# Spreading a third list's sort over two aggregations of a graph kernel, and looping the last aggregation's VectorE tiles

**Trace summary.** The page is one execution under the profiler, slowest core; times in us unless marked ns, Lnnn a source line. Parts: engine busy times, 40 slices in busy tenths (PEclk is TensorE's granted clock), DMA queues, the critical chain, the costliest instruction groups (busy, mean ns, idle before and its releaser), DMA issues. The chain is left out here.

```text
span 9108.4 us, 54033 instructions
## 1 busy us (share of the span) xinstructions
PE 2224.8 (24%) x9111; PEld 1711.1 (19%) x9112; DVE 5599.1 (61%) x8832; ACT 1092.1 (12%) x2533; POOL 5252.2 (58%) x5411
## 2 busy tenths in 40 slices
PE   2113000000000002365585320000000000259994
PEld 1112000000000002244464220000000000236663
DVE  7766488888788866466553683766666665601112
ACT  1101000000000001122232110000000000012221
POOL 0015677777777766644477556777777777442221
PEclk6556555555555555677797665555555555579997
DMA  4043344333434474111322552444444445600004
GB/s 151 25 153 78 86 110 110 107 105 108 144 107 112 112 151 89 37 29 29 104 45 33 160 129 80 111 111 111 111 110 110 110 110 103 201 18 31 30 30 127
DMA packets 458151, 869.78 MB, mean 95 GB/s; under 512 B 175134, under 2 KB 294860, under 8 KB 448192
## 3 DMA queue, kind: packets, MB, share of 16 engines
q0 software_dynamic: 239536, 575.99, 25.4%
q1 hardware_dynamic: 167648, 182.04, 6.9%
q10 hardware_dynamic: 50788, 110.02, 3.6%
HBM read 693.35 MB, written 180.71 MB: 96 GB/s over the span
## 5 line engine op out<-in xcount | busy, mean ns | idle before, releaser
L914 POOL DMA_INDIRECT agg_ring<-table,agg_idx x4320 | 4201.9, 973 | 1711.0 <-issue 1303.8
L1053 DVE TENSOR_TENSOR agg_part<-agg_ring,agg_prob 128x2048 f32 x420 | 964.6, 2297 | 217.9 <-DVE agg_wide L1091 142.5
L1091 DVE TENSOR_TENSOR agg_wide<-agg_wide,agg_part 128x2048 f32<-128x2048 f32 x420 | 960.5, 2287 | 14.4
L1820 PE MATMUL dense_tp<-all_ident,dense_xn 128*128 128x128 f32 x100 | 23.9, 425 | 2350.3 <-DVEq L1735 2350.3
L2242 DVE TENSOR_TENSOR experts_h<-experts_sg,experts_hp 128x682 f32<-128x682 f32 x106 | 91.8, 866 | 778.9 <-ACT experts_sg L2225 778.9
L1442 PE MATMUL agg_hp<-agg_xt,agg_w 128*128 128x256 f32 x1600 | 436.4, 435 | 434.8 <-ACT agg_ht L1412 339.6
L2192 PE MATMUL experts_hp<-mixture_w,experts_xt 128*128 x1696 | 517.0, 457 | 0.6 <-ACT experts_xt L2221 0.6
L2163 POOL DMA_INDIRECT yc<-experts_ysb,experts_list x105 | 103.7, 987 | 684.1 <-DVE experts_ysb L2251 684.1
L1066 DVE TENSOR_TENSOR agg_score<-agg_el,agg_er 128x640 f32<-128x640 f32 (+1 forms) x98 | 64.9, 662 | 694.9 <-ACT agg_el L1157 621.7
L1820 PEld LDWEIGHTS dense_tp<-all_ident,dense_xn 128*128 128x128 f32 x100 | 20.0, 225 | 2351.9 <-issue 2318.5
L1442 PEld LDWEIGHTS agg_hp<-agg_xt,agg_w 128*128 128x128 f32 x1600 | 352.2, 223 | 507.5 <-ACT agg_ht L1412 352.5
(11 more groups left out here) (419 smaller groups left out, 6557.0 us busy)
## 6 DMA issues: line engine op xcount, KB each, us to landing
agg_ring<-table,agg_idx POOLq DMA_INDIRECT x4320, 2.8
y<-agg_ysb ACTq DMA_DIRECT2D x25, 1024.0 KB, 4.1
rank_y<-y SPq DMA_DIRECT2D x10, 2560.0 KB, 11.7
rank_x<-x SPq DMA_DIRECT2D x30, 640.0 KB, 7.0
copies<-first_sort_words SPq DMA_DIRECT2D x16, 1024.0 KB
copies<-last_sort_words ACTq DMA_DIRECT2D x16, 1024.0 KB, 24.2
x<-rank_x SPq DMA_DIRECT2D x20, 640.0 KB, 4.1
agg<-agg_res ACTq DMA_DIRECT2D x98, 128.0 KB, 2.1
```

Of the source, the lines that this page charges most:

```text
L914: pool.indirect_dma_start(out=self.ring[:, to:to + self.RW], out_offset=None, in_=self.table, in_offset=bass.IndirectOffsetOnAxis(ap=index ...
L1053: return dve.tensor_tensor(to[:, :].rearrange("p (j h c) -> p j h c", j=UNIT, h=H), ring[:, ds(st.at(at_u), UNIT * RW)].rearrange("p (j w) ...
L1091: dve.tensor_tensor(wide[:, :], wide[:, :], part[:, :], ALU.add).then_inc(widened, 1)
L1820: mm = pe.transpose(self.tp[:, at:at + P], xn[:, c:c + P], self.ident[:, :])
```

**Old kernel.**

| what | value |
|---|---|
| median of three runs | 9125.95 us |
| profiled execution | 9110.49 us, span 9108.4 us |
| VectorE (DVE) busy | 5599.1 us, 61% |
| GpSimd (POOL) busy | 5252.2 us, 58% |
| TensorE matmuls (PE) busy | 2224.8 us, 24% |
| ScalarE (ACT) busy | 1092.1 us, 12% |
| slot gathers, `agg_ring<-table,agg_idx` | 4320, 4201.9 us busy, 973 ns each |
| weighting in the large aggregations, `agg_part` 128x2048 | 420 of 2297 ns, 964.6 us |
| adding it, `agg_wide` 128x2048 | 420 of 2287 ns, 960.5 us |

**Reference program.**

```python
edge_index = jnp.stack([src, dst])     # 206,250 edges with their loops
x = x + _L0_gnn_ref(_layernorm(x), edge_index, ...)   # list 0: groups by dst, 8 heads x 32
x = x + _L0_ffn_ref(_layernorm(x)[None], ...)[0]      # list 1: 131,072 edges, 4 heads x 4; 4 experts
x = x + _L1_gnn_ref(_layernorm(x), edge_index, ...)   # list 2: groups by src, 4 heads x 64
x = x + _L1_ffn_ref(_layernorm(x)[None], ...)[0]      # 8 experts, top 2

# attention, in each of the three:
e = leaky_relu(e_left[src] + e_right[dst])
e_exp = exp(e - segment_max(e, dst)[dst])
alpha = e_exp / segment_sum(e_exp, dst)[dst]
out = segment_sum(Wh[src] * alpha, dst)
```

**Modification.**

`EARLY`, the number of list 2's sort steps in the first aggregation, goes from 56 to 112. These now lie behind tiles 17 to 48 and list 1's sort behind tiles 0 to 16. The remaining 81 steps lie in 22 shares in the small aggregation. The first aggregation's function, which the last one shares, writes VectorE's tiles 1 to 48 as a hardware loop where no sort is beside it, which is so in the last one; before, all tiles were unrolled.

```diff
-EARLY = 56
-SHARES = 12
+EARLY = 112
+SHARES = 22
...
-                    beside.vector(dve, t)
+                    if beside.parts:
+                        beside.vector(dve, t)
...
-                    if t:
+                    if not isinstance(t, int) or t:
                         dve.wait_ge(out_stored, t * 16)
...
-                for t in range(NT):
-                    tile(t)
+                tile(0)
+                if beside.parts:
+                    for t in range(1, NT):
+                        tile(t)
+                else:
+                    with dve.Fori(1, NT) as t:
+                        tile(t)
...
-                share = Beside([(sorts[1], 0, len(sorts[1].so.steps), 0, 33), (sorts[2], 0, EARLY, 33, NT)])
+                share = Beside([(sorts[1], 0, len(sorts[1].so.steps), 0, 17), (sorts[2], 0, EARLY, 17, NT)])
                 aggregate(nc, lists[0][0], 8, 32, tabs[0], infos[0], ells[0], outs[0], True, S, share)
```

**Predicted.** The prediction took VectorE to hold the small aggregation while it sorts, and GpSimd to pace the last one. It summed -210 us (small aggregation) and +115 us (first) to about -95 us, giving 9030 us, range 8975 to 9090.

**Effect.** Faster: a run takes 1.3% less time than it did.

The change made the kernel faster. The median of four runs is 9008.72 us (9001.1 to 9013.34) beside 9124.78 us for the kernel before in the same session. The ratio is 0.9872, with a 95% interval of 0.9855 to 0.9889: about 116 us less. 9030 us had been forecast, with 8975 to 9090 as the range.

What follows compares the result with a forecast made beforehand.

Steps and rivals of the forecast that it cites:

- The small aggregation, forecast -210 us: Small aggregation: VectorE holds it while it sorts; shorter sort shares per pair of tiles save 210 us net.
- the give-back: Small aggregation, later pairs: these run at GpSimd's pace and lose some 25 to 35 us of the saving.
- the 240 us of the twelve pairs: Small aggregation: a pair of tiles falls from 61 to about 41 us, so twelve pairs save 240 us.
- The first aggregation, forecast +115 us: First aggregation: 56 more steps are 155 us of VectorE, partly absorbed, nearly all landing on tiles 0 to 16; +115 us.
- the nothing that it had for the later tiles: First aggregation, tiles after 16: they keep nearly their sorting density, at which GpSimd ran in full, so no cost was counted.
- The slack of 30 to 45 us: First aggregation: VectorE's room, including its 46 us wait for the scores' input, absorbs only 30 to 45 us of added sorting.
- The loop: Last aggregation, at GpSimd's pace: a VectorE loop in place of unrolled tiles should cost nothing that shows.
- the sum of -95 us: Whole kernel: -210 us in the small aggregation and +115 us in the first make about -95 us.

**Why the forecast was right, and where its terms were off.**

**The main cause.** The small aggregation lost its wait for VectorE. Before, GpSimd waited 276.1 us there for VectorE to free places in the ring; after, 1.2 us. The stage went from 1423.0 to 1149.0 us. That pays for 161.9 us more in the first aggregation, and 116 us remain.

**The small aggregation, forecast -210 us, measured -274 us.** The mechanism was right: a pair of tiles costs VectorE 31 us and its share of the sort on top. The forecast let a pair fall from 61 to 41 us, so that twelve pairs save 240 us, and let the later pairs give back some 25 to 35 us. Read at the starts of the tiles' results, the stage up to the end of the twelfth pair went from 834.0 to 528.5 us, which is 305 us less. The rest of it went from 589.0 to 620.5 us, which gives back 31 us:

```profile
4524.66 0.18 DVE L1288 TENSOR_TENSOR agg_res<-agg_acc,agg_den 128x16 f32<-128x16 f32 x1
...
4381.09 0.17 DVE L1294 TENSOR_TENSOR agg_res<-agg_acc,agg_den 128x16 f32<-128x16 f32 x1
```

These are the results of tile 24 before and after. So the give-back was right, and the mis-sized term is the 240 us of the twelve pairs. Their length after the change was right too (41 us forecast, 40.6 us on average). What was too short is the pair before. It was counted as nine pairs in 550 us, 61 us each. From one tile's result to that of the second tile after it, the first eleven pairs take 55 to 67 us there (median 64), and the twelfth 100.4 us. The twelfth holds a stop that the forecast had not read: VectorE waits 31 us for exponentials while ScalarE issues 16 transfers of the sorted list.

```profile
4494.75 1.35 DVE L1269 TENSOR_TENSOR agg_weighted<-agg_chunk,agg_prob 128x1152 f32<-128x1152 f32 x1 [30.92 <-ACT agg_prob L1331]
```

The stage can be read without pairs as well. After the change its 864 gathers run from end to end in 1102.7 us, 1.276 us each, and before it they took 1375.9 us. The difference, 273.2 us, is the gain. With 53 steps in the stage and not 81 it stayed at 1152.8 us, so at that pace of the gathers it has no more to give.

**What was not seen in the small aggregation** is how the gain is shared. It was treated as the worth of moving and spreading together. Spreading the unchanged 137 steps over 22 shares, with nothing moved, took the stage to 1268.5 us and the kernel to 0.983 of its time, better than the change as a whole at 0.9872. Moving the steps and leaving the rest in 12 shares gave 1.0001. The first 28 steps out of a spread stage are worth 91.5 us, the next 28 only 28.0 us. Of the 91.5 us, 24.9 are the stop: with nothing moved and the 16 transfers issued in two lots of eight, the spread stage took 1243.6 us.

**The first aggregation, forecast +115 us, measured +161.9 us.** The forecast said that nearly all of the cost lands on tiles 0 to 16, whose sorting doubles, and that later tiles, at nearly their old density, lose nothing. The lengths below are read at the starts of the results of tiles 16, 32 and 48, from 986 us on. Beside each stands how long VectorE is busy with sort instructions in it. The third column is the kernel with only list 1's sort crowded into 17 tiles, and no step moved between the aggregations.

| tiles | before: us, sorting | crowded alone | after |
|---|---|---|---|
| 0 to 16 | 742.8, 117.7 | 861.8, 214.2 | 863.5, 214.3 |
| 17 to 32 | 715.8, 96.9 | 683.2, 76.1 | 755.5, 145.9 |
| 33 to 48 | 855.6, 145.7 | 850.6, 69.8 | 856.6, 115.5 |

GpSimd's gathers in these three parts (count, busy us, mean ns, and its idle time with what ended it), before the change:

```profile
L914 POOL DMA_INDIRECT agg_ring<-table,agg_idx x564 | 561.1, 995 | 204.1 <-issue 172.1 <-DVEq L1046 22.9 <-DVE agg_part L1053 9.1
L914 POOL DMA_INDIRECT agg_ring<-table,agg_idx x535 | 528.2, 987 | 188.1 <-issue 160.9 <-DVE agg_part L1053 27.2
L914 POOL DMA_INDIRECT agg_ring<-table,agg_idx x630 | 615.7, 977 | 214.9 <-issue 190.4 <-DVE agg_part L1053 24.6
```

And after it:

```profile
L914 POOL DMA_INDIRECT agg_ring<-table,agg_idx x568 | 578.4, 1018 | 309.2 <-issue 171.3 <-DVE agg_part L1053 114.9 <-DVEq L1046 22.9
L914 POOL DMA_INDIRECT agg_ring<-table,agg_idx x533 | 521.0, 978 | 235.8 <-issue 160.4 <-DVE agg_part L1053 75.4
L914 POOL DMA_INDIRECT agg_ring<-table,agg_idx x629 | 633.0, 1006 | 198.2 <-issue 191.2 <-DVE agg_part L1053 7.1
```

Tiles 0 to 16 cost 120.7 us more, close to the +115 that the forecast had for the whole aggregation. The mis-sized term is the nothing that it had for the later tiles. Tiles 17 to 32 cost 39.7 us more: VectorE sorts 145.9 us there where it sorted 96.9, and GpSimd's wait for it goes from 27.2 to 75.4 us. Tiles 33 to 48 have 30 us less sorting than before and are 1.0 us longer, so nothing came back from them. The old density had been read at 2900 us, which is in tiles 33 to 48, and did no harm there; tiles 17 to 32 lie nearer to VectorE's limit. The kernel with the crowding alone shows the same from the other side. Going from it to the kernel after adds 70 us of sorting to tiles 17 to 32 and costs 72 us there; it adds 46 us to tiles 33 to 48 and costs 6. Those 6 us are not waiting for VectorE: the 1728 gathers of the aggregation are 24 us longer by themselves (1705.4 and 1729.8 us), nearly all of it in tiles 33 to 48; the last section shows what they stand beside. With the border at tile 25 and not 17, and the same steps, the stage was 25 us shorter.

**The slack of 30 to 45 us** was taken from VectorE's 46.2 us wait for the scores' input. After the change that wait is 46.2 us again, so it was no slack. That tiles 0 to 16 still came out near the forecast is partly luck: their extra sorting had been put at 8 us a tile, 136 us, and was 96.6 us of busy time. About 24 us more went idle, most of it waiting for the turned words (8.1 us before, 27.0 after).

**The loop** was forecast as nothing and is nothing that shows: alone it gave 1.0003 (0.9993 to 1.0012).

The two errors had opposite signs, 64 us too little on the gain and 47 us too little on the cost, and so the sum of -95 us came near the -116 measured. The total was better than its terms, and that is luck.

**What to carry to other kernels.**

Where work is hidden behind a stage, find that stage's floor first (here the number of gathers times their pace) and bring in little more than keeps it there. At its floor the small aggregation gave nothing more for 28 steps taken away (1152.8 and 1149.0 us). Some way above the floor, 28 steps cost 91.5 us, of which 24.9 were the stop at the transfers. Spread such work thinly over all the iterations before moving any of it elsewhere; here the spreading alone was worth 1.7% and needed one constant. A change made of two moves should be tried in its parts, since one of them can be paying for the other: half of the move (84 steps with the border at tile 29, ratio 0.978) beats both ends. And read the room in a stage tile by tile: 70 us of sorting cost 72 us in tiles 17 to 32, and 46 us cost 6 in tiles 33 to 48.

**What the runs showed of the hardware.**

**Gathers are longer beside some VectorE instructions.** In the first aggregation of the kernel after:

```profile
2642.26 1.22 DVE L1098 TENSOR_TENSOR agg_wide<-agg_wide 128x1024 f32<-128x1024 f32 x1
2642.69 1.60 POOL L914 DMA_INDIRECT agg_ring<-table,agg_idx  x1 [0.32 <-issue]
...
2644.60 0.95 POOL L914 DMA_INDIRECT agg_ring<-table,agg_idx  x1 [0.30 <-issue]
2644.72 0.41 DVE L1106 TENSOR_TENSOR agg_acc<-agg_acc,agg_summed 128x256 f32<-128x256 f32 x1
2645.49 7.15 DVE L190 TENSOR_TENSOR last_sort_words<-last_sort_words 128x1024 f32<-128x1024 f32 x6 [0.36 <-DVE agg_acc L1106]
2645.85 1.69 POOL L914 DMA_INDIRECT agg_ring<-table,agg_idx  x1 [0.30 <-issue]
2647.84 0.95 POOL L914 DMA_INDIRECT agg_ring<-table,agg_idx  x1 [0.30 <-issue]
2649.09 1.98 POOL L914 DMA_INDIRECT agg_ring<-table,agg_idx  x1 [0.30 <-issue]
```

A gather of 0.95 us becomes 1.6 to 2.0 us beside some of them. When each gather of the first aggregation in this trace is put down to the VectorE instruction that overlaps it longest, 473 beside the weighting (`agg_part` or `agg_wide` from `agg_ring` and `agg_prob`) last 948 ns on average, 359 beside the addition that reads `agg_part` last 948 ns, and 138 beside no VectorE work also 948 ns. But 59 beside list 2's 128x1024 min and max operations within a partition last 1174 ns, and 83 beside list 1's 128x512 ones 1098 ns. `agg_prob` and `agg_part` lie in PSUM, so the weighting and the addition read one operand from SBUF, while the min and max operations read two. Not every gather beside two such operands is longer: the median of the 59 is 949 ns, and 42 beside the small addition of the scores' inputs (`agg_el` and `agg_er`, both in SBUF) last 948 ns. So a sort step moved beside gathers costs VectorE's time and can cost some of GpSimd's as well. The 1728 gathers went from 1704.0 us before to 1729.8 us.

The Trainium skill says in GPSIMD Engine Reference, section "Key points", that GpSimd shares its SBUF interfaces with VectorE, with contention beside VectorE instructions that have two SBUF inputs. The trace agrees with that in part: 1098 to 1174 ns on average beside the sort's instructions, which are such, and 948 ns beside those with one input in PSUM, but also 948 ns beside the scores' addition. That the shared interface is the cause is the page's reading; no run here took the operands elsewhere.

**The last transfers of a long run are the dear ones.** With the 137 steps spread and nothing moved, ScalarE's queue took 27.91 us to issue 16 transfers of 1 MB in one go. Issued eight at a time, the first lot took 8.30 us and the second, 40 us later, 8.45 us. Read one by one, the first ten of the 16 took 0.45 to 1.32 us each and the last six 2.1 to 4.6 us; in the lots of eight none took over 1.37 us. The kernel before has the same pattern (the last six 2.2 to 3.4 us). What holds the last ones back was not tried.
